# Weight chunks loaded in two halves with a wait for each half, and TensorE's first dummy matmuls on a matrix of ones

## The chip, the cores and the metric

The kernel runs on one core of a Trainium2 chip. The metric is the device time of one execution in microseconds (us); a kernel's figure is the median of its timed runs.

## The reference

Four residual layers over 96 nodes with 1024 features each. Every layer normalises the rows, clips them at zero, applies a graph layer and adds the result to `x`:

```python
h = relu(layernorm(x))                       # x: 96 x 1024
q, k, v = h@wq.T+bq, h@wk.T+bk, h@wv.T+bv    # eight 1024 x 1024 f32 matrices in all
q2, k2, v2 = q@wiq.T+biq, k@wik.T+bik, v@wiv.T+biv
attn = softmax(q2·k2/8 + mask(edges))        # 16 heads of 64
x = x + (attn·v2) @ wo.T + bo                # layer 0: six + one matrices
x = x + relu(layernorm(x)) @ Wsparse.T + b   # layer 1: sparse, from the edge weights
x = x + A2 @ (relu(layernorm(x)) @ W.T + b)  # layer 2: one matrix, adjacency A2
x = x + A3 @ (relu(A3 @ (h@W1) + b1) @ W2) + b2   # layer 3: 1024 x 256 and 256 x 1024
```

The weights are 34 MB in f32, and each is read from device memory once.

## The kernel before

The weights lie in device memory as 34 *chunks* of 1 MB, `[128, 2048]` in f32: two row tiles of 128 rows (`TPC` = 2), one beside the other, so that a partition's share of a chunk is one run of 8 KB. `LOADS` is the order in which they are loaded and used: four chunks each of q, k, iq, ik, v, iv (the first 24, called whole), then four each of o and W, then W1 and W2. A chunk is named by its matrix and number: q0 to q3, k0 to k3 and so on; k3 is the eighth, o2 the 27th. They land in the ring `raw` of seven slots (`RAW_RING`). SyncE (SP) issues one DMA a chunk and, from the eighth on, first waits until the chunk that held the slot has been used (`whole_used`, counted up by TensorE).

Each engine runs a program written out in order, with semaphores between engines. TensorE (PE) begins with nine dummy matmuls on the identity (`keep_busy(WARM_UP)`), which wait for `consts` to reach 5, that is for five GpSimd (POOL) instructions that make constants; the identity is one of them. Then come the transposes of the normalised `u` (`pair_of_halves`, each against `a_s`, the identity scaled by the rows' inverse deviation, ready with `scale0`). ScalarE (ACT) and VectorE (DVE) copy the result to `h_t`.

`weights_stay` is the matmul of a whole chunk: 32 f32 matmuls with 128 x 64 of the weights stationary and 96 columns moving, which the profile shows as 64 records. It first waits for the whole chunk (`wait_raw`). For the first three chunks of a matrix it goes through tile 0 and then tile 1; for a matrix's last chunk (`ci == CPL - 1`: q3, k3, ...) it goes through the output blocks and needs both tiles in each, so that the first half of the outputs is done early. Between q0 and q1 stand three matmuls for the edges, between k3 and iq0 some for the graph.

For o, W, W1 and W2 the chunk is split into a leading and a rest part: ACT waits for it with `wait_raw` and writes `w_hi` (line 356), DVE writes `w_lo` = raw - w_hi (line 456), both of a whole chunk; PE multiplies the parts. On DVE the bias of iv (line 467, into `q_t`) stands behind the split of o2, and PE needs it to transpose `v2` (line 862).

All PE instructions but a few transposes have line 674 in the profile, as they go through the helper `mm`. PE's own instructions are fetched by DMA too (queue q8, kind "instruction"); the weights go on SP's queue q1, the small inputs on ACT's queue q10.

Of the kernel before, what the change touches and what calls it, by code (L numbers as in the profile page):

```python
# [19 lines left out]
N = 96  # L20
# [14 lines left out]
TPC = 2  # L35
# [14 lines left out]
LOADS = WHOLE + PARTED  # L50
RAW_RING = 7
SPLIT_RING = 5


WARM_UP = 9
KEEP_BUSY = (3, 6, 4)
ROWS = N + 1

# [1 line left out]
def gnn_kernel(nc, x, weights, bias_t, bias_rows, b1_row, edge_cols, edge_w, edge_rows, type_w, out):  # L60
# [6 lines left out]
    with ctx:  # L67
        def sb(name, shape, dt=f32):
            return ctx.enter_context(nc.sbuf_tensor(name, shape, dt))

        def sem(name):
            return ctx.enter_context(nc.semaphore(name))


        raw = sb("raw", [P, RAW_RING, CW])
# [58 lines left out]
        ones = sb("ones", [P, N])  # L134
# [26 lines left out]
        ps = ctx.enter_context(nc.psum_tensor("ps", [P, 8, HALF], f32))  # L161
# [14 lines left out]

        PARTS = [(0, MID, MID + HALF), (1, MID + HALF, D), (2, 0, MID)]
        SL = [slice(a, b) for _, a, b in PARTS]

        U_ORDER = (2, 0, 1)  # L180
# [9 lines left out]
            return ps[0:N, bank, 0:b - a]  # L190


        raw_in = [sem(f"raw_in{i}") for i in range(RAW_RING)]
        hi_done = sem("hi_done")
        lo_done = sem("lo_done")
        whole_used = sem("whole_used")
# [1 line left out]
        consts = sem("consts")  # L198
        S = {}

        def ev(name):

            if name not in S:
                S[name] = sem(name)
            return S[name]
# [4 lines left out]
        def raw_slot(c):  # L210
            return LOADS.index(c) % RAW_RING

        def wait_raw(eng, c):
            eng.wait_ge(raw_in[raw_slot(c)], 16 * (LOADS.index(c) // RAW_RING + 1))

        def split_index(c):
            return PARTED.index(c)
# [8 lines left out]
        def stored(c):  # L226

            name, i = c
            return NCHUNK - 2 + ["W1", "W2"].index(name) if name in ("W1", "W2") else STORED.index(name) * CPL + i

        def columns(tile):

            return slice(0, CW) if tile is None else slice(tile * D, (tile + 1) * D)
# [6 lines left out]
        @block.sync  # L240
        def _(sp_):
            for hf in range(2):
                s = slice(hf * HALF, (hf + 1) * HALF)
                sp_.dma_start(xa[0:N, s], x[:, s]).then_inc(ev(f"x_in{hf}"), 16)  # L244
            for n, c in enumerate(LOADS):
                if n >= RAW_RING:
                    old = LOADS[n - RAW_RING]
                    if old in WHOLE:
                        sp_.wait_ge(whole_used, WHOLE.index(old) + 1)
                    else:  # L250
                        sp_.wait_ge(lo_done, TPC * (split_index(old) + 1))
                sp_.dma_start(raw[:, raw_slot(c), :], weights[stored(c)]).then_inc(raw_in[raw_slot(c)], 16)
                if c == ("iq", 1):
                    sp_.wait_ge(ev("x_parts"), 1)
                    for r in (0, 32):
                        sp_.dma_start(b_rows[r:r + 4, :], bias_rows).then_inc(ev("b_in"), 16)
                    sp_.dma_start(b_rows[DH:DH + 1, :], bias_rows[2:3, :]).then_inc(ev("b_in"), 16)
            sp_.wait_ge(ev("result"), 2)
            sp_.dma_start(out[:, MID:D], xa[0:N, MID:D]).then_inc(ev("stored0"), 16)
            sp_.wait_ge(ev("stored0"), 16)  # L260
# [76 lines left out]
        def _(act):  # L337
# [10 lines left out]
            def split(c, tile=None):  # L348

                i = split_index(c)  # L350
                wait_raw(act, c)
                if i >= SPLIT_RING:
                    used, count = released(PARTED[i - SPLIT_RING])
                    act.wait_ge(used, count)
                s = columns(tile)
                act.activation(w_hi[:, i % SPLIT_RING, s], raw[:, raw_slot(c), s], ACT.Copy)\  # L356
                   .then_inc(hi_done, TPC if tile is None else 1)
# [314 lines left out]
        def _(pe):  # L672
            def mm(o, l, r, start, stop, shared=False):
                return pe.matmul(o, l, r, start=start, stop=stop, skip_group_check=shared)  # L674
# [13 lines left out]
            def weights_stay(name, ci, z):  # L688

                c = (name, ci)  # L690
                wait_raw(pe, c)
                w = raw[:, raw_slot(c), :].rearrange("p (t n) -> p t n", t=TPC)

                def columns_of(ot, t):

                    kt = TPC * ci + t
                    for half in range(2):
                        r = slice(DH * half, DH * half + DH)
                        o = ot * P + DH * half
                        last = mm(ps[r, 2 * y_slot[name] + ot // 4, ot % 4 * N:ot % 4 * N + N], w[:, t, o:o + DH],  # L700
                                  z[:, kt, :], kt == 0 and ot % 4 == 0, kt == KT - 1, shared=True)
                    return last

                if ci < CPL - 1:
                    for t in range(TPC):
                        for ot in range(KT):
                            last = columns_of(ot, t)
                else:
                    for ot in range(KT):
                        for t in range(TPC):  # L710
                            last = columns_of(ot, t)
                        if ot == KT // 2 - 1:
                            last.then_inc(ev(f"{name}_low"), 1)
                last.then_inc(whole_used, 1)
# [30 lines left out]
            def keep_busy(n):  # L745

                for _ in range(n):
                    mm(ps[:, 6, 0:P], ident[:], ident[:], True, True)
# [6 lines left out]
                    last = mm(ps[r, bank, k * N:(k + 1) * N], rows[:, c0:c0 + DH], a_s[:], True, True)  # L755
                return last

            pe.wait_ge(consts, 5)
            keep_busy(WARM_UP)

            pe.wait_ge(ev("scale0"), 1)
            for b in range(4):
# [5 lines left out]

            pe.wait_ge(ev("h_ta"), 1)
            weights_stay("q", 0, h_t)  # L770

            pe.wait_ge(ev("h_tb"), 2)
# [6 lines left out]
            for ci in range(1, CPL):  # L779
                weights_stay("q", ci, h_t)  # L780
            for ci in range(CPL):
                weights_stay("k", ci, h_t)
# [82 lines left out]
            def into_parts(rows, of, parts, start=False):  # L865

                for i in parts:
                    _, c0, c1 = PARTS[i]
                    last = mm(part_ps(i), rows, of[:, c0:c1], start, False, shared=True)
                return last  # L870

            def residual_layer(name, z, blocks, part_done):

                outs = [(part_ps(i), a, b) for i, (_, a, b) in enumerate(PARTS)]
                for ci in range(CPL - 2):
                    pe.wait_ge(blocks, ci + 1)
                    chunk((name, ci), z, outs)
                pe.wait_ge(blocks, CPL)
                last_chunks([(name, 2), (name, 3)], z, outs, part_done)
# [43 lines left out]
            i = split_index(("W1", 0))  # L923
            hi_z, lo_z = parts_of["ah3"]
            for kt in range(KT):
# [4 lines left out]
                s = slice(kt * MID, (kt + 1) * MID)  # L930
# [46 lines left out]
```

## Time and profile before

| | |
|---|---|
| median of 3 runs | 134.36 us (133.91 to 134.36) |
| the profiled execution, its own time | 131.74 us |
| its span, first to last instruction | 129.9 us |
| PE busy | 121.4 us, 93% of the span |
| DVE, ACT, POOL busy | 71.9, 45.7, 24.7 us |
| DMA | 36.83 MB, mean 284 GB/s |

A matmul's duration includes the time in the pipeline, so records overlap; the pace is the distance between starts. A row's "idle before" is the time its engine stood idle before it, with what ended it. In the tables by stretch the last three columns are the granted clock, the busy share of the 16 DMA engines and the rate. Times are in us from the span's start.

### The profile page before, as it was taken

The page shows a single profiled execution, that of the slowest core. Times are in us where ns is not written, and L with a number is a line of the kernel's source. Part 1 is how long each engine was busy: PE and PEld are TensorE (multiplying, and loading weights), DVE is VectorE, ACT ScalarE, POOL GpSimd, SP SyncE. Part 2 cuts the span into 40 slices and gives each one's busy share as a digit, 9 for nine tenths or more (in the row PEclk, how much of TensorE's full clock was granted, in tenths as well). Part 3 has the DMA queues.
Part 4 walks back from the last instruction along what each step waited for, and adds up shares of the span by engine and source line. Part 5 has one row for each costly group of instructions (what it writes and reads, how often), then busy time and mean ns, then how long its engine had stood idle before and what let it go on. Part 6 is the DMA issues. An engine that isn't in the chain of part 4 may idle for free.

```text
span 129.9 us, 4491 instructions
## 1 busy us (share of the span) xinstructions
PE 121.4 (93%) x2031; PEld 111.5 (86%) x2031; DVE 71.9 (55%) x149; ACT 45.7 (35%) x86; POOL 24.7 (19%) x55
## 2 busy tenths in 40 slices
PE   3979999999999989999999999999998899999980
PEld 3977999999998989999999999988796788787870
DVE  2875987603230150122943658579838899448641
ACT  4366600000026000000595479487911397004200
POOL 5048899500086000000054000000000000000000
PEclk9999999999999999999999999999999999999999
DMA  4899999999999999999989997999900000000004
GB/s 141 288 350 416 416 429 414 419 416 410 411 424 414 421 419 419 411 416 391 394 300 391 414 383 285 335 419 419 429 18 0 0 5 0 0 0 0 5 0 121
DMA packets 5965, 36.83 MB, mean 284 GB/s; under 512 B 1197, under 2 KB 1294, under 8 KB 1594
## 3 DMA queue, kind: packets, MB, share of 16 engines
q1 hardware_dynamic: 5250, 36.38, 69.6%
q8 instruction: 16, 0.26, 0.8%
q10 hardware_dynamic: 696, 0.17, 0.6%
q14 instruction: 3, 0.02, 0.0%
HBM read 36.15 MB, written 0.39 MB: 281 GB/s over the span
## 4 chain that ended last, share of the span: by engine, by line
PE 84%; DMA 6%; DVE 5%; issue 2%; SPq 1%; ACT 0%; DVEq 0%
PE ps L674 82%; DMA raw<-weights 6%; DVE u L650 2%; PE ps L834 1%; DVE stats L480 1%; PE ps L862 1%; SPq L244 1%; DVE mv L484 1%; DVE a_s L649 0%; DVE xa L668 0%; DVE rstd L488 0%; DVE u L632 0%; PE ps L808 0%; DVE a_s L635 0%; DVE set_a_lo L476 0%
## 5 line engine op out<-in xcount | busy, mean ns | idle before, releaser
L674 PE MATMUL ps<-h_t,raw 128*64 128x96 f32 x768 | 32.7, 246 | 0.9 <-DMA raw<-weights 0.7
L674 PEld LDWEIGHTS ps<-h_t,raw 128*64 128x64 f32 x768 | 32.0, 137 | 1.7 <-DVE h_t L521 0.8
L456 DVE TENSOR_TENSOR w_lo<-raw,w_hi 128x2048 fp32r<-128x2048 f32 x10 | 22.6, 2287 | 3.4 <-ACT w_hi L356 3.4
L356 ACT ACTIVATE w_hi<-raw 128x2048 fp32r<-128x2048 f32 x10 | 18.9, 1910 | 5.3 <-DMA raw<-weights 4.4
L398 ACT ACTIVATE arena<-arena,nmx 96x96 f32<-96x96 f32 x16 | 5.7, 360 | 22.1 <-DVE nmx L602 22.1
L674 PE MATMUL ps<-q_t,raw 128*64 128x96 f32 x256 | 11.5, 247 | 0.7 <-issue 0.7
L674 PEld LDWEIGHTS ps<-q_t,raw 128*64 128x64 f32 x256 | 10.8, 137 | 1.2 <-issue 1.1
L674 PE MATMUL ps<-k_t,raw 128*64 128x96 f32 x256 | 11.1, 246 | 0.0
L674 PE MATMUL ps<-z_t,raw 128*64 128x96 f32 x256 | 11.0, 246 | 0.0
L674 PEld LDWEIGHTS ps<-k_t,raw 128*64 128x64 f32 x256 | 10.8, 137 | 0.1
L674 PEld LDWEIGHTS ps<-z_t,raw 128*64 128x64 f32 x256 | 10.7, 137 | 0.1
L674 PE MATMUL ps<-ident 128*128 128x128 f32 x44 | 7.7, 341 | 2.2 <-POOL digit L274 2.2
L674 PEld LDWEIGHTS ps<-ident 128*128 128x128 f32 x44 | 7.1, 248 | 2.7 <-POOL digit L274 2.2
L674 PE MATMUL ps<-w_hi,set_a_hi 128*96 128x256 f32 (+1 forms) x30 | 8.3, 320 | 0.5 <-DVE set_a_lo L476 0.5
L674 PE MATMUL ps<-w_hi,set_b_hi 128*96 128x256 f32 (+1 forms) x32 | 8.8, 314 | 0.0
L467 DVE TENSOR_TENSOR arena<-ps,bt 128x384 f32<-128x384 f32 x4 | 2.2, 558 | 11.6 <-PE ps L674 11.6
L674 PE MATMUL ps<-w_hi,set_b_lo 128*96 128x256 f32 (+1 forms) x32 | 8.6, 308 | 0.0
L674 PE MATMUL ps<-w_lo,set_b_hi 128*96 128x256 f32 (+1 forms) x32 | 8.6, 308 | 0.0
L388 ACT ACTIVATE dsq<-deg 96x2 f32<-96x2 f32 x1 | 0.2, 203 | 23.1 <-DVE deg L573 23.1
L674 PE MATMUL ps<-w_lo,set_a_hi 128*96 128x256 f32 (+1 forms) x30 | 8.2, 318 | 0.0
L674 PE MATMUL ps<-w_hi,set_a_lo 128*96 128x256 f32 (+1 forms) x30 | 8.2, 318 | 0.0
L480 DVE BATCH_NORM_STATS2 stats<-ps 96x6 f32<-96x256 f32 (+1 forms) x9 | 4.5, 514 | 6.6 <-PE ps L674 6.6
(144 smaller groups left out, 163.5 us busy)
## 6 DMA issues: line engine op xcount, KB each, us to landing
raw<-weights SPq DMA_DIRECT2D x34, 1024.0 KB, 9.3
xa<-x SPq DMA_DIRECT2D x2, 192.0 KB, 2.8
out<-xa SPq DMA_DIRECT2D x1, 288.0 KB, 2.6
out<-xa ACTq DMA_DIRECT2D x1, 96.0 KB, 2.1
xa<-bias_rows SPq DMA_DIRECT2D x2, 16.0 KB
bt<-bias_t ACTq DMA_DIRECT2D x1, 24.0 KB, 12.4
ecol_i<-edge_cols ACTq DMA_DIRECT2D x1, 18.0 KB, 2.6
arena<-edge_rows ACTq DMA_DIRECT2D x1, 12.0 KB
```

What stands on the lines that cost most here:

```text
L244: sp_.dma_start(xa[0:N, s], x[:, s]).then_inc(ev(f"x_in{hf}"), 16)
L356: act.activation(w_hi[:, i % SPLIT_RING, s], raw[:, raw_slot(c), s], ACT.Copy)\
L388: act.activation(dsq[:], deg[:], ACT.Sqrt).then_inc(ev("dsq"), 1)
L398: last = act.activation(probs[:, h, :], probs[:, h, :], ACT.Exp, bias=nmx[:, h:h + 1], scale=-1.0, accum_out=sm[:, h:h + 1])
L456: dve.tensor_tensor(w_lo[:, i % SPLIT_RING, s], raw[:, raw_slot(c), s], w_hi[:, i % SPLIT_RING, s].bitcast(f32), ALU.subtract)\
L467: dve.tensor_tensor(dst[:, 4 * b:4 * b + 4, :], yt_ps(y_slot[name], b), bt[:, bias_of[name], 4 * b:4 * b + 4].unsqueeze(2).broadcast_to((P ...
L480: return dve.bn_stats(stats[:, i, seg, :], xt)
L484: dve.bn_aggr(mv[:, i, :], stats[:, i, 0:nseg, :]).then_inc(ev(f"mv{i}"), 1)
L650: dve.tensor_scalar(u[:, SL[part]], part_ps(part), mv[:, i, 0:1], 0.0, ALU.subtract, ALU.max)\
L674: return pe.matmul(o, l, r, start=start, stop=stop, skip_group_check=shared)
L834: last = pe.transpose(ps[0:N, 4 + b, k * N:(k + 1) * N], probs[:, 4 * b + k, :], ident[0:N, 0:N])
L862: last = pe.transpose(v2_ps(b)[:, k * P:(k + 1) * P], q_t[:, 2 * b + k, :], ident[:])
```

## The change

The semaphore of a ring slot becomes two, one for each 128-row tile; SP issues two DMAs of 512 KB for a chunk (`[128, 1024]`, runs of 4 KB), tile 0 first. `wait_raw` takes the tiles to wait for: ACT waits for both, as does PE for a matrix's last chunk; for the other whole chunks PE waits for tile 0 before its first 16 matmuls and for tile 1 before the other 16. TensorE's dummies no longer wait for POOL's constants but for `ones`, a memset of DVE; they are 15 and multiply 128 x 96 ones by 128 x 96 ones.

```diff
-WARM_UP = 9
+WARM_UP = 15
...
-        raw_in = [sem(f"raw_in{i}") for i in range(RAW_RING)]
+        raw_in = [[sem(f"raw_in{i}_{t}") for t in range(TPC)] for i in range(RAW_RING)]
...
-        def wait_raw(eng, c):
-            eng.wait_ge(raw_in[raw_slot(c)], 16 * (LOADS.index(c) // RAW_RING + 1))
+        def wait_raw(eng, c, tiles=range(TPC)):
+
+            for t in tiles:
+                eng.wait_ge(raw_in[raw_slot(c)][t], 16 * (LOADS.index(c) // RAW_RING + 1))
...
-                sp_.dma_start(raw[:, raw_slot(c), :], weights[stored(c)]).then_inc(raw_in[raw_slot(c)], 16)
+                for t in range(TPC):
+                    s = columns(t)
+                    sp_.dma_start(raw[:, raw_slot(c), s], weights[stored(c)][:, s])\
+                       .then_inc(raw_in[raw_slot(c)][t], 16)
...
-                wait_raw(pe, c)
...
                 if ci < CPL - 1:
                     for t in range(TPC):
+                        wait_raw(pe, c, (t,))
                         for ot in range(KT):
                             last = columns_of(ot, t)
                 else:
+                    wait_raw(pe, c)
...
-            pe.wait_ge(consts, 5)
-            keep_busy(WARM_UP)
+            pe.wait_ge(ev("ones"), 1)
+            for _ in range(WARM_UP):
+                mm(ps[0:N, 6, 0:N], ones[:], ones[:], True, True)
```

At the start of PE's program, up to the edge matmuls behind q0, stood (a row is a group of equal instructions; the names are output<-inputs, then the shape and the semaphores waited for):

```order
-L674 MATMUL ps<-ident 128x128 [waits consts]
-L674 MATMUL ps<-ident 128x128 x8
-L674 MATMUL ps<-a_s,u 64x96 [waits h0,scale0]
...
-L674 MATMUL ps<-h_t,raw 64x96 [waits raw_in0,h_ta]
-L674 MATMUL ps<-h_t,raw 64x96 x31
-L674 MATMUL ps<-z_t,coef 128x512 [waits erow,coef,h_tb]
```

and now stand:

```order
+L679 MATMUL ps<-ones 96x96 [waits ones]
+L679 MATMUL ps<-ones 96x96 x14
+L679 MATMUL ps<-a_s,u 64x96 [waits h0,scale0]
...
+L679 MATMUL ps<-h_t,raw 64x96 [waits raw_in0_0,h_ta]
+L679 MATMUL ps<-h_t,raw 64x96 x15
+L679 MATMUL ps<-h_t,raw 64x96 [waits raw_in0_1]
+L679 MATMUL ps<-h_t,raw 64x96 x15
+L679 MATMUL ps<-z_t,coef 128x512 [waits erow,coef,h_tb]
```

The order is the same; q0's one wait has become two, one in its middle, and the dummies wait for another thing. Further on, at k2 and k3 on PE (slots 6 and 0 of the ring), before the graph matmuls:

```order
-L674 MATMUL ps<-h_t,raw 64x96 [waits raw_in6]
-L674 MATMUL ps<-h_t,raw 64x96 x31
-L674 MATMUL ps<-h_t,raw 64x96 [waits raw_in0]
-L674 MATMUL ps<-h_t,raw 64x96 x31
-L674 MATMUL ps<-arena 96x192 [waits edge_rows,counted]
```

```order
+L679 MATMUL ps<-h_t,raw 64x96 [waits raw_in6_0]
+L679 MATMUL ps<-h_t,raw 64x96 x15
+L679 MATMUL ps<-h_t,raw 64x96 [waits raw_in6_1]
+L679 MATMUL ps<-h_t,raw 64x96 x15
+L679 MATMUL ps<-h_t,raw 64x96 [waits raw_in0_1,raw_in0_0]
+L679 MATMUL ps<-h_t,raw 64x96 x31
+L679 MATMUL ps<-arena 96x192 [waits edge_rows,counted]
```

k2 is now waited for by tile; k3, the last chunk of its matrix, still needs all of its bytes before its first matmul.

## Rows read from the trace of the kernel before

**Rows 1.** The page's chain that ended last, by engine

```profile
PE 84%; DMA 6%; DVE 5%; issue 2%; SPq 1%; ACT 0%; DVEq 0%
```

**Rows 2.** The chain in order of time, its start: start, duration, what

```profile
1.68 7.27 DMA raw<-weights
8.95 0.14 issue
9.09 18.61 PE ps L674 x427
```

**Rows 3.** What PE waited for: total, times, longest

```profile
PE ps L674 <- issue: 0.9, 3, 0.4
```

**Rows 4.** PE's timeline: start, duration, instruction, count, idle before

```profile
2.25 4.21 PE L674 MATMUL ps<-ident 128*128 128x128 f32 x18 [2.25 <-POOL digit L274]
6.39 2.01 PE L674 MATMUL ps<-a_s,u 96*64 96x96 f32 x32
9.09 2.86 PE L674 MATMUL ps<-h_t,raw 128*64 128x96 f32 x64 [0.69 <-DMA raw<-weights]
...
27.87 3.85 PE L674 MATMUL ps<-h_t,raw 128*64 128x96 f32 x88 [0.17 <-issue]
...
52.51 5.50 PE L674 MATMUL ps<-k_t,raw 128*64 128x96 f32 x128
57.84 2.81 PE L674 MATMUL ps<-h_t,raw 128*64 128x96 f32 x64
...
97.76 0.83 PE L674 MATMUL ps<-ident 128*128 128x128 f32 x6
```

**Rows 5.** Stretches early on: engines' busy time, granted clock, DMA share, GB/s

```profile
3.50:4.00 0.50, 0.50 (x4) 0.50 (x4) 0.50 (x1) 0.00 (x0) 0.00 (x0) 1.00 0.33 131
6.50:7.00 0.50, 0.50 (x8) 0.50 (x10) 0.07 (x1) 0.48 (x1) 0.00 (x0) 1.00 0.80 246
7.50:8.00 0.50, 0.50 (x18) 0.50 (x16) 0.41 (x2) 0.00 (x0) 0.00 (x0) 1.00 0.97 378
```

**Rows 6.** DVE's timeline at the start

```profile
0.91 0.14 DVE L492 MEMSET ones<- 128x96 f32 x1
...
5.91 0.27 DVE L511 TENSOR_SCALAR a_s<-ident,rstd 96x96 f32<-96x96 f32 x1
...
7.34 0.80 DVE L521 COPY h_t<-ps 128x192 f32<-128x192 f32 x2 [0.77 <-PE ps L674]
```

**Rows 7.** The eighth weight load, k3: issue and time from issue to landing

```profile
L252 SPq DMA_DIRECT2D raw<-weights x1: 328/328/328, 12.0 to 12.0; - x1
...
DMA to landing us min/median/max: 16.1/16.1/16.1
```

**Rows 8.** DMA packets, 85 to 89 us, weights alone: share of 16 engines

```profile
DMA packets 225, 1.71 MB, mean 428 GB/s; under 512 B 16, under 2 KB 16, under 8 KB 16
...
q1 hardware_dynamic: 225, 1.71, 101.2%
```

**Rows 9.** The same, 11.80 to 11.82 us: one 4 KB packet

```profile
q10 hardware_dynamic: 1, 0.00, 49.7%
```

**Rows 10.** The same, 84.25 to 84.26 us: one packet that closes a load

```profile
q1 hardware_dynamic: 1, 0.00, 5.6%
```

**Rows 11.** The page's DMA rate in 40 slices of 3.25 us, and PE's code queue

```profile
GB/s 141 288 350 416 416 429 414 419 416 410 411 424 414 421 419 419 411 416 391 394 300 391 414 383 285 335 419 419 429 18 0 0 5 0 0 0 0 5 0 121
...
q8 instruction: 16, 0.26, 0.8%
```

**Rows 12.** ACT's timeline at the split of o2

```profile
77.12 1.91 ACT L356 ACTIVATE w_hi<-raw 128x2048 fp32r<-128x2048 f32 x1 [0.90 <-DMA raw<-weights]
```

**Rows 13.** DVE's timeline behind it: o2's rest, iv's bias in two halves

```profile
79.14 2.29 DVE L456 TENSOR_TENSOR w_lo<-raw,w_hi 128x2048 fp32r<-128x2048 f32 x1 [0.52 <-ACT w_hi L356]
81.46 0.56 DVE L467 TENSOR_TENSOR q_t<-ps,bt 128x384 f32<-128x384 f32 x1
82.78 0.56 DVE L467 TENSOR_TENSOR q_t<-ps,bt 128x384 f32<-128x384 f32 x1 [0.76 <-PE ps L674]
```

## The prediction

> **What bounds the kernel now.** I read the chain of work that ended last first. TensorE has 84% of it and DMA 6% [rows 1]; in order of time the DMA part is one stretch at the start, the first weight chunk, issued at 1.68 and landed 7.27 later, at 8.95, with PE starting 0.14 behind it at 9.09 [rows 2]. From there to 98 PE hardly stops: the list of what PE waited for has, for the middle of the kernel, only three short waits with no releaser in the profile, 0.9 in all [rows 3]. So time can be had in front of q0, and a gain there survives only where nothing else comes last further on. Then I looked for what is nearly last. The first place is the weight stream: the rate per slice is flat at 410 to 429 GB/s from 10 to 58 us [rows 11], so in this stretch the weights come as fast as the queue can bring them, whatever PE does. The second is the split of o2 at 77 to 82 us, where ACT waits for a DMA and DVE goes from o2's rest straight to the bias of iv with no idle time [rows 12, 13].
>
> **The front, part by part.** PE's dummies wait for POOL until 2.25 now [rows 4]; the ones are there at 0.91 + 0.14 = 1.05 [rows 6], so dummies start at about 1.1. Nine f32 dummies are 18 records in 4.21 [rows 4]. Thirty records of 96 columns at that pace take 30 x 4.21 / 18 x 96 / 128 = 5.26 and end at 6.36, just before the transposes start at 6.39 [rows 4], which wait for `a_s`, done at 5.91 + 0.27 = 6.18 [rows 6]. The dummies cost nothing and do not bring the transposes forward.
>
> The clock: the granted column reads 1.00 in every stretch, but PE's record count goes from 8 in the half microsecond at 6.50 to 18 in that at 7.50 [rows 5]. I read this as the level of 1.2 GHz before about 7.2 and that of 2.4 GHz after, some 5 us after the first dummy. With dummies from 1.1 the rise comes at the same moment or up to 1.15 earlier. At the same moment the 32 transposes take 2.01 as now [rows 4]; at the upper level throughout they take 32 x 0.04125 = 1.32, with the pace from 64 records more between the rows of 2.86 and 5.50 [rows 4].
>
> q0 can start when three things are there. The transposes: they end at 6.39 + 2.01 = 8.40, and a next group starts about 0.17 before the last one's end (52.51 + 5.50 = 58.01 against 57.84 [rows 4]), so 8.23, or 7.71 at the upper clock. The first copy of `h_t`: 7.34 + 0.40 = 7.74 [rows 6]. Tile 0 of q0: between half of a chunk's time at full rate before the present landing, 8.95 - 2.48 / 2 = 7.71 (the 2.48 is worked out below), and no earlier at all, 8.95. I take 7.7, as the two DMAs are issued one behind the other on one queue. q0 thus starts at 8.23 instead of 9.09: 0.86 gained at that place, with bounds 0 and 1.38.
>
> **What the halves cost the stream.** No load of 4 KB runs is in the trace, but packets are. Of weights alone, 225 packets in 4 us, 16 of them small, take 101.2% of 16 engines [rows 8]: 0.309 for 8 KB. A single 4 KB packet takes 49.7% of 16 x 0.02 = 0.159 [rows 9], more than half. A load's closing packet takes 5.6% of 16 x 0.01 = 0.009 [rows 10]. On one engine 1 MB is now 8 x 0.309 + 0.009 = 2.48, and afterwards 16 x 0.159 + 2 x 0.009 = 2.56. That is 0.08 more for every chunk, with bounds 0 and 0.2 (the upper one since the crowded start ran 8 KB packets at 246 to 378 GB/s [rows 5] against 428 [rows 8], so the lone 4 KB packet may flatter).
>
> Now the step that decides. k3 needs both of its tiles before its first matmul, so halves do not help it. It was issued at 12.0 and landed 16.1 later, 28.1 [rows 7]; with the 0.14 of [rows 2] it could have started at 28.24. It did start at 27.87 + 24 x 0.04125 = 28.86, as 64 of the 88 records in that group are its own [rows 4]. The margin is 0.62. Eight chunks at 0.08 more make the landing 0.64 later: k3 can start at 28.88. So PE reaches k3 up to 0.86 earlier and waits there; what is gained in front is given back, and the sum at this point is +0.02. k2 and the earlier chunks, waited for by tile, hide the same lag.
>
> **Behind k3.** The added waits: 18 whole chunks get a second wait in the middle, six a double one at the start, and ACT ten double ones. A chunk's start that waits for two things already shows no idle (the row at 57.84 [rows 4]), so I cost them at nothing; that cover goes where the data is late. SP issues twice as often, 0.33 each [rows 7], long ahead of the landing.
>
> PE's code comes by DMA, 16 packets of 16 KB [rows 11], and the waits without a releaser [rows 3] may be late code. If such a packet waits behind one weight packet, it waits up to 0.309 - 0.159 = 0.15 less: two of the three waits are behind k3, so 0 to -0.3, and I take -0.1. The Trainium skill, DMA: Bandwidth & Descriptors, section "Queues, rings and completion order", says that an engine takes turns between queues packet by packet, which would give the whole -0.3 if code is what PE lacks; no row of before shows whose packet a code packet waited for.
>
> At o2 the stream's lag has grown to 27 x 0.08 = 2.2. Part of it vanishes: the rate falls to 300 GB/s in the slice at 65 us and to 391 in its neighbours [rows 11], time in which the queue had run dry and waited for slots: (1 - 300/416) x 3.25 + 2 x (1 - 391/416) x 3.25 = 1.3. So o2 lands some 0.9 later. Behind it stands the split on ACT at 77.12, the rest on DVE to 79.14 + 2.29 = 81.43, and iv's bias at 81.46; the second half of the bias then waits 0.76 for PE [rows 12, 13]. The lag exceeds that slack by 0.1: +0.1, with bounds 0 and 2.2 - 0.76 = 1.4. The layers after it have their weights in hand and run as now.
>
> **The sum.** 0.02 - 0.1 + 0.1 = 0.0 on the profiled execution's own 131.74, whose span is 129.9 with 1.8 around it. The median of the runs shown is 134.36, 2.6 above the profiled execution; the difference of the two kernels is what I carry over, and it is nothing: 134.3. A measurement of this kernel tells about 0.5%, 0.67 us, from no change.
>
> **Rivals.** (a) *Forecast*: the gain in front is given back at k3. (b) *The stream keeps its time or more, and the gain stays.* For it: the first chunk took 7.27 where a chunk takes 2.48, and the DMA engines were only 33% busy in the half microsecond at 3.50 [rows 5]; if the halves close part of such holes, every later landing moves forward. With no lag at k3 PE gains the margin of 0.62; with a hole of 0.3 to 0.8 closed, the whole 0.86 to 1.38. With -0.1 for the code that is 133.6 to 132.9, 133.3 in the middle. Against it: that hole stands before the first chunk and has no visible tie to the packets' size. (c) *Slower: the halves make the stream a bound.* Place: k3, price 8 times the extra per chunk less the margin; it decides from 0.62 / 8 = 0.08 on, just where I stand. At the upper 0.2 a chunk takes 2.68 against PE's 64 x 0.04125 = 2.64: k3 starts 8 x 0.2 - 0.62 = 0.98 later, and o2 lands 27 x 0.2 - 1.3 = 4.1 later, against which 0.98 and the 0.76 stand: 2.4 more. That is 135.3 with k3 alone and 137.7 at worst. Against it: the packets measured say 0.08. (d) *The change does not do what it says*: tile 0 lands with tile 1, because both spread over the same 16 engines. Then q0 starts at 9.09, and k3 at 28.88 still: 134.4.
>
> Rival (c) has a rule beside it. The Trainium skill, DMA: Bandwidth & Descriptors, section "Bandwidth", asks for 1 MB or more in a DMA for 75% of the peak, with about 2 us fixed in each. An estimate from that page: two halves in turn would take 2.0 more per chunk, and the kernel would be bound by the weights and tens of microseconds slower. The trace has loads lying over one another at 428 GB/s, so the fixed part does not add up in a full queue.
>
> **How the numbers follow.** Chances: (a) 0.40, (b) 0.33, (c) 0.17, (d) 0.10. Faster by over 0.5% needs 133.7 or less: nearly all of (b), 0.28, and 0.02 of (a). Slower by over 0.5% is 0.15 of (c) and 0.02 of (a). The rest, 0.53, is the same. The range leaves out the far end of (c) and a little beyond (b): 132.9 to 135.3, where (a) alone would have 133.9 to 134.9.
>
> **What would show it.** Dummies from 1.1; tile 0 of q0 landed by 7.7 and q0 begun at 8.2; 4 KB packets of about 0.16 and a chunk every 2.56; a new wait of PE on a weight DMA at k3, about 0.6 to 0.8 long, with k3 starting near 28.9; iv's bias up to 0.1 later against PE. I am wrong if k3 starts without a wait (b), if PE waits again and again on weights (c), or if q0 still starts at 9.1 (d). What I trust least is the landing of k3, a difference of two numbers of the same size.

## The result, and the profile after

The change made the kernel slower. Its median is 135.13 us (134.65 to 137.48, 6 runs) against 133.45 (131.88 to 134.36, 6 runs) for the kernel before on the same chip: a ratio of 1.018, interval 1.012 to 1.024. The forecast was 134.3 and no change; the time lies inside the range, the sign is missed. Single executions of either kernel differ by 2 to 3 us, and the profile of before (131.74) is one of its fastest; ratios below leave disturbed executions out, so a ratio need not be the quotient of two medians. The changed kernel's profile is of an execution of 134.65, span 132.8.

The chain of work that ended last, by engine, answers to [rows 1]:

```profile
PE 77%; DMA 9%; DVE 5%; SPq 4%; issue 3%; ACT 0%; DVEq 0%
```

Its pieces at the start, [rows 2], and PE's waits, [rows 3] (total, times, longest):

```profile
6.24 11.82 DMA raw<-weights
18.20 10.85 PE ps L679 x256
29.16 8.40 PE ps L679 x176
```

```profile
PE ps L679 <- issue: 2.4, 6, 0.8
PE ps L679 <- DVE ones L497: 1.1, 1, 1.1
PE ps L679 <- DVE a_s L516: 1.1, 1, 1.1
PE ps L679 <- DMA raw<-weights: 0.8, 1, 0.8
```

The waits without a releaser, 0.9 in three before, are 2.4 in six. PE's timeline, for [rows 4], shows where:

```profile
1.10 4.89 PE L679 MATMUL ps<-ones 128*96 128x96 f32 x30 [1.10 <-DVE ones L497]
7.04 1.54 PE L679 MATMUL ps<-a_s,u 96*64 96x96 f32 x32 [1.05 <-DVE a_s L516]
8.41 2.81 PE L679 MATMUL ps<-h_t,raw 128*64 128x96 f32 x64
...
18.20 13.82 PE L679 MATMUL ps<-h_t,raw 128*64 128x96 f32 x320 [0.79 <-DMA raw<-weights]
...
37.70 1.95 PE L679 MATMUL ps<-q_t,raw 128*64 128x96 f32 x41
40.01 5.50 PE L679 MATMUL ps<-q_t,raw 128*64 128x96 f32 x128 [0.36 <-issue]
46.03 1.12 PE L679 MATMUL ps<-q_t,raw 128*64 128x96 f32 x22 [0.53 <-issue]
...
52.38 1.21 PE L679 MATMUL ps<-k_t,raw 128*64 128x96 f32 x24 [0.84 <-issue]
...
64.47 5.50 PE L679 MATMUL ps<-h_t,raw 128*64 128x96 f32 x128 [0.18 <-issue]
70.22 2.77 PE L679 MATMUL ps<-h_t,raw 128*64 128x96 f32 x61 [0.25 <-issue]
...
75.93 2.86 PE L679 MATMUL ps<-z_t,raw 128*64 128x96 f32 x63 [0.22 <-issue]
...
85.60 0.59 PE L679 MATMUL ps<-x_hi,pick_x 97*96 97x512 f32 x2
```

The reader is to see three stretches. Up to q0 the change gains 0.68 (8.41, was 9.09). From q0 to k3 it loses 0.98: q3 waits 0.79 for its second tile, and k3 starts at 29.16, was 28.86. From k3 to the end of iv it loses 2.63: the first instruction behind iv starts at 85.60, before at 82.67. Behind that both kernels take 47.2. In the last stretch there is no wait on weights, only six gaps. A gap costs more than the idle time printed, as a group's last records still drain: the 41 records from 37.70 on end at 39.65, and the last, of 0.25, started at 39.40; the next was due 0.04 later and came at 40.01, 0.57 late with 0.36 idle. Worked out so, from start to start, the gaps behind k3 are 3.6 after and 1.1 before: the 2.5 that was lost.

What the gaps wait for follows from their places. A program of some 4,100 matmul and weight-load records gets 16 packets of 16 KB on q8 in both kernels, one for each 256 records, and the gaps are 256 or a multiple of 256 records apart (before at record 961, 1473, 1729; after at 1473, 1730, 1985, 2497, 2754, 3009). In front of the gap that ends at 40.01, the stretch from 37.50 to 38.70 holds one such packet, of 0.058 x 16 x 1.2 = 1.11 us:

```profile
q1 hardware_dynamic: 126, 0.46, 97.1%
q8 instruction: 1, 0.02, 5.8%
```

It ended 1.38 before PE went on, and each gap of the changed kernel has a packet that ended 1.2 to 1.5 before its end. So I measure how late code is by the time from PE's entry into a block of 256 to the start of the packet for the next: in the changed kernel 2.8 to 3.9 throughout 24 to 86 us, in the profiled kernel before up to 3.9 at 38 us and 1.2 to 2.5 for most packets from 48 to 75. PE uses up a block in some 5.3; 3.9 of delay, 1.05 for the packet and 1.35 from its end to the next record make 6.3. (The Trainium skill, Advanced Engine Details and Errata, section "ISA Cache", gives cache lines of 16 KB for 256 instructions; the packets and gaps here agree.)

The stream itself, [rows 11], and 20 to 60 us of it:

```profile
GB/s 120 220 395 341 411 416 411 403 412 395 410 406 405 407 413 406 405 406 401 412 296 228 290 375 405 328 371 360 329 355 32 0 5 0 0 0 5 0 0 118
```

```profile
DMA packets 4450, 16.25 MB, mean 406 GB/s; under 512 B 502, under 2 KB 502, under 8 KB 4442
...
q1 hardware_dynamic: 4442, 16.14, 101.5%
```

The same 40 us moved 16.64 MB at 416 GB/s before, 2.4% more. A second profile of the kernel before, further down, has 391 GB/s there, so two profiles do not show that the halves cost this rate. DVE at the start, [rows 6], and at o2, [rows 12, 13]:

```profile
5.17 0.69 DVE L485 BATCH_NORM_STATS2 stats<-xa 96x6 f32<-96x512 f32 x1 [0.73 <-DMA xa<-x]
...
6.72 0.27 DVE L516 TENSOR_SCALAR a_s<-ident,rstd 96x96 f32<-96x96 f32 x1
...
82.58 2.29 DVE L461 TENSOR_TENSOR w_lo<-raw,w_hi 128x2048 fp32r<-128x2048 f32 x1 [0.65 <-ACT w_hi L361]
84.78 0.55 DVE L472 TENSOR_TENSOR q_t<-ps,bt 128x384 f32<-128x384 f32 x1
85.72 0.56 DVE L472 TENSOR_TENSOR q_t<-ps,bt 128x384 f32<-128x384 f32 x1 [0.39 <-PE ps L679]
```

### The profile page after: what moved, and what is told of

It reads as the page before. It is cut to its first block, busy times and chain, and to the rows that moved or that the text cites. A ratio compares the mean times of both kernels' runs of the same rounds, so it can differ in the third digit from the quotient of the medians.

```text
span 132.8 us, 4560 instructions
## 1 busy us (share of the span) xinstructions
PE 122.7 (92%) x2043; PEld 112.2 (84%) x2043; DVE 72.7 (55%) x149; ACT 45.9 (35%) x86; POOL 24.8 (19%) x55
## 4 chain that ended last, share of the span: by engine, by line
PE 77%; DMA 9%; DVE 5%; SPq 4%; issue 3%; ACT 0%; DVEq 0%
PE ps L679 74%; DMA raw<-weights 9%; SPq L256 3%; DVE u L655 2%; PE ps L841 1%; DVE stats L485 1%; PE ps L869 1%; SPq L246 1%; DVE mv L489 1%; DVE a_s L654 0%; DVE xa L673 0%; DVE rstd L493 0%; DVE u L637 0%; PE ps L815 0%; DVE a_s L640 0%
## 5 line engine op out<-in xcount | busy, mean ns | idle before, releaser
L679 PE MATMUL ps<-h_t,raw 128*64 128x96 f32 x768 | 33.7, 247 | 1.3 <-DMA raw<-weights 0.8
L336 POOL TENSOR_TENSOR arena<-arena,rs 96x384 f32<-96x384 f32 x4 | 3.2, 824 | 26.9 <-DVE rs L612 26.9
L679 PE MATMUL ps<-a_s,u 96*64 96x96 f32 (+1 forms) x98 | 5.5, 252 | 1.8 <-DVE a_s L516 1.1
```

Source lines behind the costliest of these rows:

```text
L336: pool.tensor_tensor(probs[:, 4 * b:4 * b + 4, :], probs[:, 4 * b:4 * b + 4, :], rs[:, 4 * b:4 * b + 4].unsqueeze(2).broadcast_to((N, 4, N ...
```

## The experiments

**Which part costs.** First the new dummies alone (before, with the edit below), the halves alone (the changed kernel with the old nine dummies), and halves for the first chunk only, with the new dummies.

```diff
-WARM_UP = 9
+WARM_UP = 15
...
-            pe.wait_ge(consts, 5)
-            keep_busy(WARM_UP)
+            pe.wait_ge(ev("ones"), 1)
+            for _ in range(WARM_UP):
+                mm(ps[0:N, 6, 0:N], ones[:], ones[:], True, True)
```

> The kernel before with the new dummies alone (15 on the ones). Theory C (code): the changed kernel loses its time because PE's code packets start later behind a weight stream with twice the queued packets, so that PE stands without a releaser, 2.4 us in all against 0.9. Then this kernel has the old stream: code packets start 1.2 to 3.9 us after the block before began as now, about 0.9 of waits without a releaser, and a time within 0.7 us of before. Rival P (place): the six more dummies shift where PE's code blocks end against the weights, and that alone makes the waits; then this kernel has 2 us or more of them and is 1.5 us slower. Rival S (stream): the 0.08 us more per chunk is the loss; same here as C.

134.09 (12 runs) against 133.62, ratio 1.005 (1.001 to 1.010). The dummies alone gain nothing: q0 has its weights at 9.40, later than before, and PE is idle ahead of it:

```profile
PE ps L674 <- DMA raw<-weights: 1.4, 1, 1.4
```

Its code waits are 2.1, in three, one of 1.6. That is more than theory C expected (0.9), and the kernel is not the 1.5 slower that rival P set beside such waits: neither came true in full.

> The changed kernel with the old nine dummies on the identity: two DMAs a chunk and the waits by tile alone. Theory C: waits of PE without a releaser of 2 us or more, 1.5 to 2.5 us slower than before. Rival P: waits as before (0.9), within 0.7 us of before. Rival S: 0.3 to 1 us slower, by waits of PE on weight DMAs at q3 and k3 and not by waits without a releaser.

135.98, ratio 1.020 (1.012 to 1.028): the whole loss is there without the new dummies. Its profile, at about its median time, has the most code waits of the three kernels. Its PE timeline shows q3's wait and the first instruction behind iv, and then come its code waits:

```profile
17.75 13.76 PE L679 MATMUL ps<-h_t,raw 128*64 128x96 f32 x320 [0.42 <-DMA raw<-weights]
...
87.10 0.59 PE L679 MATMUL ps<-x_hi,pick_x 97*96 97x512 f32 x2
```

```profile
PE ps L679 <- issue: 4.2, 6, 1.1
```

This profile separates late code from the weights. q0 starts at 8.34, so the halves bring the front gain without the new dummies. k3 starts at 28.69, 0.17 earlier than before, and behind q3 PE waits for no weights. Yet the first instruction behind iv comes at 87.10, 4.43 later than before. From k3's start to that instruction PE takes 53.81 in the profile of before, 54.87 in the second one further down, 56.44 after the change and 58.41 here. Less the gaps behind k3, worked out from start to start (1.1, 2.1, 3.6 and 5.6), that is 52.7 to 52.8 in all four: late code is the whole difference in this stretch.

In the next, SP's loop cuts only the first chunk, and PE waits by tile only there:

```diff
-                for t in range(TPC):
+                for t in range(TPC) if n == 0 else (None,):
```

> Only the first chunk of q0 in two DMAs, waited for by tile, and the new dummies; all other chunks whole, as before. If the halves behind the first chunk cause the loss and the front gain stands by itself: q0 starts at 8.3 to 8.5, waits without a releaser stay at 0.9 in all (0.5 to 1.5), no weight wait at q3 or k3, and the kernel is 0.4 to 1 us (0.3 to 0.7%) faster than before. Rival (an earlier PE runs into late code whatever the size of the later loads): the gain is gone by 60 us in waits without a releaser of 1.5 or more, and the time is within 0.5% of before.

133.55 against 133.76, ratio 1.002 (0.996 to 1.007). q0 starts at 8.16, as hoped, and the gain is gone all the same; the rival held. From k3 to the end of iv PE takes 56.56, with gaps of 4.0:

```profile
PE ps L679 <- issue: 3.0, 5, 0.8
...
PE ps L679 <- DMA raw<-weights: 0.8, 2, 0.4
```

So late code is not the halves' alone. Whole chunks have it too, and what PE gains in front it hands back there. The halves behind the first chunk cost the rest (1.018 against 1.002). That they do so by making code later still is an argument from these times: the gaps of single profiles overlap, 1.1 to 4.0 with whole chunks and 3.6 and 5.6 with halves.

**Packets or DMAs.** One DMA a chunk with runs of 4 KB (the weights stored tile by tile), and two DMAs a chunk of 64 partitions each with runs of 8 KB, both waited for:

```diff
-                sp_.dma_start(raw[:, raw_slot(c), :], weights[stored(c)]).then_inc(raw_in[raw_slot(c)], 16)
+                sp_.dma_start(raw[:, raw_slot(c), :].rearrange("p (t n) -> p t n", t=TPC),
+                              weights[stored(c)].rearrange("t p n -> p t n")).then_inc(raw_in[raw_slot(c)], 16)
```

> The kernel before, one DMA of 1 MB a chunk and one wait, but the weights lie tile by tile in device memory, so that a chunk is 256 runs of 4 KB. If the number of queued packets makes the code late (theory C, packets): waits without a releaser of 2 us or more and 1.5 to 2.5 us slower. If it is the number of DMAs (theory C, DMAs): waits of about 0.9, and no more than 0.5 us slower by the stream's 0.08 a chunk at q3 and k3.

134.54, ratio 1.011 (1.004 to 1.018), code waits 2.9 in five; q0 also waits 1.7 for its weights, 0.7 before. Smaller runs in the same number of DMAs bring 0.4 to 1.8% of loss: some of the whole, perhaps all of it.

> The kernel before with two DMAs of 512 KB a chunk, each of 64 partitions with runs of 8 KB, both waited for at the chunk's start. Packets are as many and as large as before, DMAs twice as many. Theory C, packets: waits without a releaser of about 0.9, within 0.7 us of before. Theory C, DMAs: 2 us or more of such waits, 1.5 to 2.5 us slower.

184.77, ratio 1.382 (1.370 to 1.395): it tells nothing of the number of DMAs, since loads to 64 partitions came at half the rate, 225 GB/s from 20 to 60 us.

**Code out of the way.** `columns_of` with one matmul of 128 stationary columns where two of 64 stood: half the instructions in the whole chunks, so half the code, in the changed kernel and in the kernel before.

```diff
-                    for half in range(2):
-                        r = slice(DH * half, DH * half + DH)
-                        o = ot * P + DH * half
-                        last = mm(ps[r, ...], w[:, t, o:o + DH], z[:, kt, :], ...)
-                    return last
+                    o = ot * P
+                    return mm(ps[:, ...], w[:, t, o:o + P], z[:, kt, :], ...)
```

> The changed kernel with half as many matmuls in the whole chunks: 128 columns of the weights stationary instead of 64, the same work in half the instructions. Theory C (late code): a block of PE's code now lasts some 10.6 us instead of 5.3, so a code packet that starts 3.9 us into a block and is in use 1.4 us behind its end is in time; waits without a releaser fall from 2.4 to 0.5 us or less and the time by 2 us or more against the changed kernel, unless a 128-wide matmul is slower than two of 64 (0.0825 us a pair now). Rival S (the weight stream): nothing changes for the stream, waits at q3 and k3 as before, the time stays within 0.7 us of the changed kernel.

> The kernel before with the same half as many matmuls. Theory C: its 0.9 us (in one run 2.1) of waits without a releaser go, 0.5 to 1.5 us faster than before if the pace holds. With both wide, the changed kernel should then be no slower than the one before, by its start up to 0.7 us faster. Rival S: no change here, and the changed kernel stays 1 to 2 us slower than this one.

149.68 with the change and 150.92 without (ratios to before 1.120, 1.114 to 1.125, and 1.129, 1.123 to 1.134). Both are slower, as the wide matmuls take longer, but neither has a wait without a releaser, and now the change is the faster one by 1.24 (149.42 to 149.87 against 150.40 to 151.14), by its start:

```profile
7.60 3.81 PE L679 MATMUL ps<-h_t,raw 128*128 128x96 f32 x32
```

```profile
9.41 3.78 PE L674 MATMUL ps<-h_t,raw 128*128 128x96 f32 x32 [1.44 <-DMA raw<-weights]
```

With code in time the front gain survives, as theory C asks. This pair alone does not rule out the weight stream, though: a chunk now keeps PE busy for 32 x 0.113 = 3.6 us, longer than a chunk takes to load, so a slower stream would not show here either.

**How much may be queued.** `RAW_RING` = 4 instead of 7, after and before, and then the ring of 7 with at most 4 (before; first chunk in halves) or 3 (after) whole chunks on their way or unread:

```diff
+                back = DEPTH if n < len(WHOLE) else RAW_RING
-                if n >= RAW_RING:
-                    old = LOADS[n - RAW_RING]
+                if n >= back:
+                    old = LOADS[n - back]
```

> The changed kernel with a weight ring of 4 chunks instead of 7, so that at most 8 loads of 9 packets an engine are queued, and in the middle of the kernel fewer. If the code is late because it queues behind what is there of packets (theory C, depth), code packets start 2.5 us or less after the block before began, the waits without a releaser fall to 1 us or less, 1 to 2 us faster than the changed kernel. If the depth does not matter (theory C, each packet's turn), they start 3 to 4 us after as now and the time stays. A ring too small for the stream would show as waits of PE on weight DMAs.

> The kernel before with the ring of 4. Theory C, depth: code packets start 2.5 us or less after the block before began also from 25 to 45 us, where they take 3.2 to 3.9 now; the waits without a releaser (0.9) go; 0 to 1 us faster. Depth without effect: within 0.7 us of before, or slower by waits on weight DMAs.

> The kernel before, but SP lets at most 4 of the 24 whole chunks be on their way or unread at once (before: 7); the ring of 7 buffers and the rest stay. Depth theory (a code packet of PE waits behind the weight packets that are already queued on its DMA engine, so that fewer of them let it through sooner): code packets of 16 KB start at most 2.5 to 3 us after the code block before them came into use, where they took up to 3.9 in the kernel before; waits without a releaser fall from 0.9 to 0.4 or less in all; 0 to 1 us faster than before. Rival (the number queued does not matter, only how busy the DMA engines are): the same delays, waits of 0.9 and the same time within 0.5%. If 4 is too few for the stream, PE waits on weight DMAs and the kernel is slower by their sum.

> The changed kernel, but at most 3 of the 24 whole chunks (6 halves, 48 weight packets of 4 KB on each DMA engine) on their way or unread at once. Depth theory: code packets start under 3 us after the block before came into use, where they took 3.2 to 3.9 in the changed kernel; waits without a releaser fall from 2.4 to 1 or less; about 1 to 1.5 us faster than the changed kernel (0 to 0.7% over before). Rival (the packets' number in the queue does not matter, the halves' smaller packets do by themselves): waits stay at 2 or more, 1.5 to 2% slower than before. If 3 is too few, PE waits on weight DMAs in the middle of the kernel, and its sum is the loss.

> The same, and at most 4 of the 24 whole chunks on their way or unread at once. Depth theory: front gain kept and the waits without a releaser at 0.4 or less: 0.5 to 1.5 us (0.4 to 1.1%) faster than before, the fastest of the four. Rival (depth does not matter): as the one with the first chunk alone in halves.

All five are slower than before: 145.41, 142.57, 140.77, 149.71 and 140.06 (ratios 1.080, 1.052, 1.038, 1.118, 1.048, each within 0.01). The weights of o come late, and PE waits 6 to 10 us for iv's bias, which stands behind their split. For code the two kernels with depth 4 already say something: waits without a releaser are none and 0.3, where the same kernels without a limit have 0.9 and 3.0. The others are less clear: with the ring of 4 code waits are 2.7 after, at a median delay of 3.68, where 1 or less was expected, and 0.8 before; with 3 chunks after they are 1.1. To keep the weights ahead, the last kernels limit what is on its way, not what is unread, and one runs the kernel before again for a second profile:

```diff
+                if n >= IN_FLIGHT:
+                    wait_raw(sp_, LOADS[n - IN_FLIGHT])
                 if n >= RAW_RING:
```

> The kernel before, unchanged, for a second profile of it. If late code is a matter of how the code packets happen to fall in an execution: waits without a releaser of 2 to 3 in all instead of 0.9, on a span of 131 to 132.5, and q0 at 9.1 again. If the halves alone bring the waits: 0.9 (0.5 to 1.3) and a span near 129.9. The ratio of the times is 1.00 in both cases (0.994 to 1.006).

> The kernel before, but SP issues a chunk only when the third chunk before it has landed (at most 3 MB and 27 packets on a DMA engine at once, where 7 chunks and 63 packets could be); the ring of 7 stays, so weights are still read as far ahead. Theory of the queued bytes or packets: code packets start 1 to 2.5 us after the code block before them came into use, no waits without a releaser above 0.3 in all, and 0.5 to 2 us faster than before. Rival (only that the queue is busy matters, or the time of the request itself): delays of 2.3 to 3.9 and the same time within 0.5%. If 3 chunks leave holes in the stream, its rate between 20 and 58 us falls below 410 GB/s and PE waits on weights.

> The same with at most 2 chunks (18 packets an engine) on their way. Theory of the queue: code packets still sooner, 0.5 to 1.7 us after the block, no waits without a releaser; 0.5 to 2 us faster than before if the stream keeps its rate. Rival: delays as before. It is likelier here that holes show: if the landing of one chunk and the first packet of the next lie over 2.5 us apart, the rate falls and PE waits on weights, by up to some us in all.

> The changed kernel with at most 3 chunks (6 halves, 54 packets of 4 KB or closing ones an engine) on their way: the same bytes as the kernel before with 3 chunks, twice the packets. If the number of packets queued delays the code: delays near those of before (2.3 to 3.5), waits without a releaser 0.5 to 1.5, and 0.5 to 1 us faster than the changed kernel. If the bytes do: code packets 1 to 2.5 us after the block, no such waits, the front gain kept, and 0.5 to 2 us faster than before. If neither does: waits of 2 to 3 and 1.5 to 2% slower than before.

> The changed kernel with at most 2 chunks (4 halves, 36 packets an engine) on their way. If the bytes on their way set the delay of the code: packets 0.5 to 2.1 us after the block before, as in the kernel before with 2 chunks, and no waits of PE without a releaser between 15 and 80 us; o's weights late by some us at the split for o, so 136 to 142 in all. If the number of packets does: delays of 2.5 to 3.9 and 2 to 5 us of such waits, as in the kernel before with 3 chunks (27 packets), on top of the late weights.

In the last one the same wait stands ahead of each half, for the fifth half before it:

> The changed kernel with at most 5 halves (2.5 MB, 45 packets an engine) on their way. If the bytes set the delay and there is a depth between: delays of 1 to 3, waits without a releaser of 1 or less, the stream within 2% of 406 GB/s between 20 and 58 us, and 0.5 to 2 us faster than the changed kernel, so within 0.5% of before or better. If not: waits of 2 or more and 135 or slower, or a wait at the split for o.

Code delay is the median between 24 and 70 us, worked out from the trace's records as above; waits are PE's in the profile. Delays and waits are of one execution each, whose time stands beside them, so they compare only roughly with those of an execution nearer to its kernel's median or further from it.

| kernel | on its way | its execution, us | code delay, us | code waits | weight waits | median us | ratio (interval) |
|---|---|---|---|---|---|---|---|
| before | 7 MB, 63 packets an engine | 131.74 | 2.95 | 0.9 | 0.7 | 133.3 to 133.8 | 1 |
| before again | the same | 135.33 | 3.50 | 2.2 | none | 133.56 | 1.004 (0.999 to 1.009) |
| before, 3 chunks | 3 MB, 27 | 133.26 | 3.66 | 2.0 | 1.2 | 133.78 | 1.004 (0.999 to 1.008) |
| before, 2 chunks | 2 MB, 18 | 138.03 | 1.27 | none | 1.6 | 141.06 | 1.038 (1.027 to 1.048), of two executions |
| after | 7 MB, 126 | 134.65 | 3.70 | 2.4 | 0.8 | 135.13 | 1.018 (1.012 to 1.024) |
| after, 3 chunks | 3 MB, 54 | 138.31 | 3.67 | 4.8 | none | 136.32 | 1.012 (1.004 to 1.020) |
| after, 5 halves | 2.5 MB, 45 | 134.34 | 2.94 | 0.5 | 2.1 | 133.50 | 0.996 (0.990 to 1.003) |
| after, 2 chunks | 2 MB, 36 | 152.66 | 2.69 | 0.2 | 7.1 | 153.13 | too few runs |

The kernel before with 2 chunks has PE as far by the end of iv as the profiled one, 82.69 to 82.67, though q0 started 0.28 later there and took 4.47 instead of 2.86; then o's late weights cost 4.6:

```profile
82.69 0.59 PE L677 MATMUL ps<-x_hi,pick_x 97*96 97x512 f32 x2
87.90 1.06 PE L865 MATMUL ps<-ident,q_t 128*96 128x128 f32 x4 [4.61 <-DVE q_t L470]
```

The second profile of before has more code waits than the first. The 0.9 belongs to one of that kernel's fastest executions, and these belong to the slowest of twelve (131.99 to 135.33):

```profile
PE ps L674 <- issue: 2.2, 6, 0.7
```

And 5 halves on their way give the loss back: 133.50 against 133.59 for before, with an interval that does not meet the changed kernel's. The stream is not what gave it back: it ran at 390 GB/s from 20 to 60 us, where the changed kernel has 406 and 2% of that at most was expected to go. The waits moved, from code to weights and to o:

```profile
PE ps L683 <- DMA raw<-weights: 2.1, 3, 1.0
PE ps L873 <- DVE q_t L476: 1.7, 1, 1.7
...
PE ps L683 <- issue: 0.5, 1, 0.5
```

What follows: with 2 to 2.5 MB on their way PE's code waits are 0.5 or less, and with 3 MB there is no such gain. The number of packets alone does not set the delay, as 45 packets in 2.5 MB let code through sooner than 27 in 3 MB. The bytes alone do not seem to either: at 2 MB the halves have twice the delay of the whole chunks, but that is one profile each, of kernels far apart in time. When PE asks for a block is not in the trace, and what in the DMA engines holds it back stays open. None of these kernels beats the kernel before: where less in the queue brings code in time, weights come late.

## Why the prediction was wrong

- **The front** was nearly right. Tile 0 landed at 7.73 (forecast 7.7), the dummies began at 1.10, and q0 at 8.41 where 8.23 was forecast. The 0.18 is on the side that I held fixed: x's second half came later, its statistics at 5.17, so `a_s` was done at 6.99 instead of 6.18. The second profile of before has the statistics at 5.06, so this is not the change's doing. The transposes made up for most of it, 1.54 instead of 2.01.
- **The stream**: 0.08 more per chunk was forecast. Over 20 to 60 us a 4 KB packet takes (1.015 x 640 - 502 x 0.009) / 3940 = 0.164, not 0.159, and an 8 KB one before (1.004 x 640 - 261 x 0.009) / 2022 = 0.317, not 0.309: 0.10 more per chunk. The lag does not grow evenly: q3 landed at 18.06 instead of 16.60, k3 at 29.02 instead of 28.04, 0.98 later where 0.64 was forecast, and with the halves alone k3 landed at 28.19, 0.15 later. That the gain is gone by k3 was right (29.16, forecast 28.88), but q3 took it, which was not foreseen: PE waited 0.79 there and started q3 at 18.20, before at 17.96. At k3 itself the new wait is 0.3 from start to start, where 0.6 to 0.8 was forecast.
- **The step that failed** is the one on code "Behind k3", with -0.1 and bounds of 0 and -0.3. It measured +2.5 on the profiled executions, and the measured difference of the medians is 1.7 with the 0.3 of k3 in it. I had seen that the gaps may be late code, and then priced the delay as one weight packet of 0.309, with a smaller one to come. No row said that a code packet waits for only one. The packets start 0.7 to 1.6 us into a block in the kernel before with 2 chunks on their way, up to 3.9 with seven, and 2.8 to 3.9 after the change; if PE asks for a block when it enters the one before, which no run shows, 3.9 is by estimate some twelve packets of 0.309. The bounds allowed code to come sooner and left no room for its coming later. At k3, +0.02 was forecast and +0.30 came.
- The Trainium skill's turn by packet (DMA: Bandwidth & Descriptors, "Queues, rings and completion order") was misread in that step: a packet there is a group of about 9 to 17 descriptors, where a packet of the profile is one run of 8 or 4 KB. An estimate from that page is 9 x 0.309 to 17 x 0.309 = 2.8 to 5.3 us behind whole chunks, near the 2.5 to 3.9 seen with 3 of them, and half as much behind halves, of which the runs show no sign (2.8 to 4.4 with 3 chunks). With 2 whole chunks the delay of 0.7 to 1.6 lies below the estimate.
- **o2**: +0.1 was forecast from the stream's lag. Its rest on DVE came 3.44 later (82.58, was 79.14), but PE came 2.93 later too, and the second half of the bias still waits 0.39 for PE: it cost nothing. Most of o2's lag is PE's own: its two DMAs were issued at 73.10 and 73.47, before at 70.61, because the slot came free later.
- **The rivals**: (c) had the sign, and a time (135.3) that fits, but its place and mechanism were others: weights as the bound at k3. (d) is refuted by q0, (b) by k3. The 2.0 more per chunk, estimated beside (c), did not come: loads of 512 KB ran at 406 GB/s. That 135.13 lies in the range is luck: the upper end is the price of (c), and the forecast stood on 134.36 for the kernel before, which measured 133.45 here. The case that came true, PE bound by its own code, stood in no rival, although the three waits of [rows 3] were its signs and a look at what lies between two of them, 256 records, would have named it.

## What to carry to other kernels

Here the gaps a multiple of 256 records apart, each 1.2 to 1.5 us behind the end of a code packet, were late code. Look for such places where PE waits without a releaser while a deep queue of loads is full: code can then be a bound beside the loads, and a gain ahead of it counts only if the code keeps up. Before loads are cut into smaller ones, see how late the code packets already are, and take a second profile of the same kernel: here one and the same program had 0.9 and 2.2 us of such waits.

## What the runs showed of the hardware

- A load to 64 partitions, two of them for each chunk, ran at 225 GB/s from 20 to 60 us, against 416 for loads to 128. The packets took 100.3% of the 16 engines' time, so one of 8 KB took (1.003 x 640 - 281 x 0.009) / 1095 = 0.58 instead of 0.32.
- One f32 matmul with 128 stationary columns takes longer than two with 64: 224 of them took 25.25 us, 0.113 each, where a pair of 64 takes 2 x 0.04125 = 0.083.
- Idle time in front of q0 can cost the clock. In the kernel with the new dummies alone PE was idle for 1.36 there, and then the granted clock is 0.50, the level of 1.2 GHz: 8 matmul records in the half microsecond where 18 ran two and a half microseconds earlier, and q0 takes 4.49 instead of 2.86. In the wide kernel without the change it was idle for 1.44 and the granted clock stayed at 1.00 (last columns: granted clock, DMA share, GB/s):

```profile
7.00:7.50 0.50, 0.50 (x18) 0.50 (x16) 0.40 (x2) 0.26 (x1) 0.00 (x0) 1.00 0.67 246
...
9.50:10.00 0.50, 0.50 (x8) 0.50 (x10) 0.50 (x1) 0.22 (x1) 0.50 (x1) 0.50 1.06 429
```
